# Attention scores as four-head products on 64-row halves of TensorE, and fewer masked copies of K

## The diff under test

Scores are made per group of 64 partitions: K has four slots, each masked by the partition's head within its 64. A product contracts over 64 rows, gives four heads (128 columns), and the two row halves write two adjacent PSUM banks. GpSimd makes three slots and ScalarE one; VectorE makes none. The second factor of the score scaling and the first two blocks of V's spreading become one tensor-tensor operation each over wider patterns. To free a bank, the small statistics products share one of the two score banks, with waits for it, and TensorE's `within` steps move ahead of the scores.

```diff
+RG, RH = 2, NH // QG // 2
+RK = RH * HD
-DVE_HEADS, POOL_HEADS = 2, 5
+POOL_HEADS = 3
-PE_WITHIN = {1: "s1 d2", 4: "d3", 5: "s2", 8: "s3"}
+PE_WITHIN = {1: "d2", 2: "s1", 5: "d3", 6: "s2", 9: "s3"}
-PE_ROUND = "project_qk+1 turn+2 turn_probs-2 score+0 project_v+0 mix-2 within"
+PE_ROUND = "project_qk+1 turn+2 turn_probs-2 within score+0 project_v+0 mix-2"
-DVE_ROUND = "mask_dve+1 attend-3 within scale+0 spread_v+0"
+DVE_ROUND = "attend-3 within scale+0 spread_v+0"
-        KX = [carve([QG, HG, P]) for _ in range(AB - 1)]
+        KX = [carve([QG, RH, P]) for _ in range(AB)]
...
-        psS = PS[5]
-        psPT = PS[6][:, :].rearrange("p (g n) -> p g n", g=G)
+        psPT = PS[2][:, :].rearrange("p (g n) -> p g n", g=G)
...
             def score(t, u):
...
-                for j in range(BPT):
-                    r = slice(j * PADN, (j + 1) * PADN)
-                    for g in range(QG):
-                        last = mm(psS[r, g * HG * PADN:(g + 1) * HG * PADN], QK[u][:, 0, g, r], KX[u][:, g, :, r], start=True, stop=True)
+                for g in range(QG):
+                    for i in range(RG):
+                        rows_i = slice(i * RK, (i + 1) * RK)
+                        for j in range(BPT):
+                            r = slice(j * PADN, (j + 1) * PADN)
+                            last = mm(psPair[r, i, g * RH * PADN:(g + 1) * RH * PADN], QK[u][rows_i, 0, g, r], KX[u][rows_i, g, :, r],
+                                      start=True, stop=True)
                 last.then_inc(s_scored, 1)
...
-                for h in range(DVE_HEADS, DVE_HEADS + POOL_HEADS):
-                    last = pool.tensor_scalar(KX[u][:, :, h, :], QK[u][:, 1], CO[:, C_HEAD + h:C_HEAD + h + 1], 0.0, ALU.mult, ALU.add)
+                for h in range(POOL_HEADS):
+                    last = pool.tensor_scalar(KX[u][:, :, h, :], QK[u][:, 1], CO[:, C_SLOTMASK + h:C_SLOTMASK + h + 1], 0.0, ALU.mult, ALU.add)
...
-            def mask_dve(t, u):
-                dve.wait_ge(s_qk_taken, t + 1)
-                free(dve, s_scored, t - 2)
-                shape = [P, QG, DVE_HEADS, P]
-                v.tensor_tensor(KX[u][:, :, 0:DVE_HEADS, :], QK[u][:, 1].unsqueeze(2).to_broadcast(shape),
-                                const(C_HEAD, DVE_HEADS).unsqueeze(1).unsqueeze(3).to_broadcast(shape), ALU.mult).then_inc(s_k_masked_dve, 1)
...
-                for j in range(BPT // 2):
-                    last = v.tensor_scalar(VX[u][:, j, :, 0:GD], psV[j].rearrange("p (g c) -> p g c", g=G),
-                                           SREP[:, bass.ds(t * BPT + j, 1)], None, ALU.mult)
-                last.then_inc(s_v_spread, 1)
+                half = BPT // 2
+                v.tensor_tensor(VX[u][:, 0:half, :, 0:GD], PS[3][:, :].rearrange("p (j g c) -> p j g c", j=half, g=G),
+                                SREP[:, t * BPT:t * BPT + half].unsqueeze(2).unsqueeze(3).to_broadcast([P, half, G, GD]),
+                                ALU.mult).then_inc(s_v_spread, 1)
```

More of the change, by code:

```diff
@@ L42 @@
 C_HMASK = C_ROW + P
-C_HEAD = C_HMASK + GD
-C_MHALF = C_HEAD + HG
+C_MHALF = C_HMASK + GD
 C_ALL = C_MHALF + QT
@@ L69, in constants @@
     c[:, C_MHALF:C_MHALF + QT] = -0.5
-    c[:, C_HEAD:C_HEAD + HG] = p[:, None] // HD == np.arange(HG)
     return c
@@ L92 @@
 POOL_START = "a0 c0 a1 e0 c1".split()
-PE_WITHIN = {1: "s1 d2", 4: "d3", 5: "s2", 8: "s3"}
+PE_WITHIN = {1: "d2", 2: "s1", 5: "d3", 6: "s2", 9: "s3"}
 ACT_WITHIN = {-1: "f1", 0: "g1", 3: "f2", 4: "g2", 6: "f3", 7: "g3"}
-DVE_WITHIN = {-2: "e1", -1: "f1 a2", 0: "g1 b2 c2", 1: "h1 s1 d2", 2: "r1 e2 a3", 3: "f2 b3 c3", 4: "g2 d3", 5: "h2 s2 e3", 6: "r2 f3",
+DVE_WITHIN = {-2: "e1", -1: "f1 a2", 0: "g1 b2 c2", 1: "h1 s1 d2", 2: "e2 r1 a3", 3: "f2 b3 c3", 4: "g2 d3", 5: "e3 h2 s2", 6: "r2 f3",
               7: "g3", 8: "h3 s3", 9: "r3"}
@@ L201, in build @@
         ROWS = carve([3, D])
-        AW_at = at[0]
         AW = carve([4, KC * D])
@@ L206, in build @@
         QK = [carve([2, QG, P]) for _ in range(AB)]
-        KX = [carve([QG, HG, P]) for _ in range(AB - 1)]
-        KX.append(W2flat[:, AW_at:AW_at + QG * HG * P].rearrange("p (a b c) -> p a b c", a=QG, b=HG))
-        assert QG * HG * P <= 4 * KC * D
+        KX = [carve([QG, RH, P]) for _ in range(AB)]
         SALL = carve([AB, G * GH, PADN])
@@ L260, in build @@
         Y = sb("Y", [P, 2, D])
-        PS = [ctx.enter_context(nc.psum_tensor(f"PS{i}", [P, 512], f32)) for i in range(8)]
+        PS = [ctx.enter_context(nc.psum_tensor(f"PS{i}", [P, 512], f32)) for i in range(5)]
+        psPair = ctx.enter_context(nc.psum_tensor("PS5", [P, 2, 512], f32))
+        PS += [psPair[:, r, :] for r in range(2)] + [ctx.enter_context(nc.psum_tensor("PS7", [P, 512], f32))]
         psT = PS[0][:, 0:KC * P].rearrange("p (k n) -> p k n", k=KC)
@@ L272, in build @@
         psA = PS[7][:, 0:G * (GD + GH)].rearrange("p (g c) -> p g c", g=G)
[L273 to L277, removed]
+        psE = [PS[i][:, 0:D] for i in (1, 6, 0, 7)]
+        psVar = [PS[2][:, 0:QT]] * 3 + [PS[5][:, 256:256 + QT]]
+        psAbs = PS[5][:, 256:260]
+        psRep = PS[5][:, 256:256 + QT * BPT]
+        psSame = PS[5][:, 384:384 + QT * PADN]
         WB = H[:, :, :].rearrange("p t d -> p (t d)").rearrange("p (u k h) -> p u k h", u=2, k=KC)
@@ L309, in build @@
         s_k_masked_act = sem("k_masked_act")
-        s_k_masked_dve = sem("k_masked_dve")
         s_k_masked_pool = sem("k_masked_pool")
@@ L443, in batch_mean @@
                 mm(ps[q], const(C_MEAN, P), SM[:, row, QT * q:QT * (q + 1)], start=True, stop=True).then_inc(s_batch_means, 1)
+            scores_next = [0]
+            scores_bank = []
             def batch_var(q):
@@ L448, in batch_var @@
                 if q == 3:
-                    pe.wait_ge(s_scales_read, 4)
+                    free(pe, s_s_scaled, scores_next[0])
+                    scores_bank.append((s_var["batch"], 4))
                 batch_mean(psVar, q)
@@ L457, in scale_layouts @@
                 free(pe, s_scales_read, 2 * q)
+                free(pe, s_s_scaled, scores_next[0])
+                scores_bank.append((s_scales_read, 2 * q + 2))
                 mm(psRep, const(C_REP, P), DV[:, QT * q:QT * (q + 1), :].rearrange("p t b -> p (t b)"), start=True, stop=True)
@@ L499, in score @@
                 pe.wait_ge(s_k_masked_act, t + 1)
-                pe.wait_ge(s_k_masked_dve, t + 1)
                 pe.wait_ge(s_k_masked_pool, t + 1)
                 free(pe, s_s_scaled, t)
-                for j in range(BPT):
-                    r = slice(j * PADN, (j + 1) * PADN)
-                    for g in range(QG):
-                        last = mm(psS[r, g * HG * PADN:(g + 1) * HG * PADN], QK[u][:, 0, g, r], KX[u][:, g, :, r], start=True, stop=True)
+                for used in scores_bank:
+                    pe.wait_ge(*used)
+                scores_bank.clear()
+                scores_next[0] = t + 1
+                for g in range(QG):
[5 more added lines that the diff above has]
+                                      start=True, stop=True)
                 last.then_inc(s_scored, 1)
@@ L514, in turn_probs @@
                 for g in range(G):
-                    last = nc.tensor.transpose(psPT[:, g, :], S[u][:, g * GH:(g + 1) * GH, :].rearrange("p h n -> p (h n)"), const(C_IDENT, P))
+                    at = (g % RG * QG + g // RG) * GH
+                    last = nc.tensor.transpose(psPT[:, g, :], S[u][:, at:at + GH, :].rearrange("p h n -> p (h n)"), const(C_IDENT, P))
                 last.then_inc(s_p_turned, 1)
@@ L702, in take_qk @@
                 free(act, s_k_masked_act, t - 2)
-                free(act, s_k_masked_dve, t - 2)
                 nc.scalar.activation(QK[u], psQK, ACT.Copy).then_inc(s_qk_taken, 1)
@@ L708, in mask_act @@
                 free(act, s_scored, t - 2)
-                for h in range(DVE_HEADS + POOL_HEADS, HG):
-                    last = nc.scalar.activation(KX[u][:, :, h, :], QK[u][:, 1], ACT.Copy, scale=CO[:, C_HEAD + h:C_HEAD + h + 1])
+                for h in range(POOL_HEADS, RH):
+                    last = nc.scalar.activation(KX[u][:, :, h, :], QK[u][:, 1], ACT.Copy, scale=CO[:, C_SLOTMASK + h:C_SLOTMASK + h + 1])
                 last.then_inc(s_k_masked_act, 1)
@@ L1035, in scale_scores @@
                 free(dve, s_p_turned, t - 2)
-                v.tensor_tensor(S[u][:, :, 0:NP], psS[:, :].rearrange("p (h n) -> p h n", n=PADN)[:, :, 0:NP],
-                                SIG[:, bass.ds(t, 1), 0:NP].to_broadcast([P, G * GH, NP]), ALU.mult).then_inc(s_s_scaled, 1)
+                v.tensor_tensor(S[u][:, :, 0:NP].rearrange("p (i h) n -> p i h n", i=RG),
+                                psPair[:, :, 0:QG * RH * PADN].rearrange("p i (h n) -> p i h n", n=PADN)[:, :, :, 0:NP],
+                                SIG[:, t, 0:NP].unsqueeze(1).unsqueeze(1).to_broadcast([P, RG, QG * RH, NP]), ALU.mult).then_inc(s_s_scaled, 1)
                 dve.wait_ge(s_s_scaled, t + 1)
@@ L1068, in _ @@
```

(2 more changed lines are left out.)

## The program it belongs to

```python
# NH = 16 heads of HD = 16 features; bitlinear norms over a whole sequence and quantises
q = _bitlinear(x, w_q).reshape(bsz, seq_len, NH, HD).transpose(0, 2, 1, 3)
k = _bitlinear(x, w_k).reshape(bsz, seq_len, NH, HD).transpose(0, 2, 1, 3)
v = _bitlinear(x, w_v).reshape(bsz, seq_len, NH, HD).transpose(0, 2, 1, 3)
scores = jnp.einsum('bhqd,bhkd->bhqk', q, k) * SCALE
attn = jax.nn.softmax(scores, axis=-1)
out = jnp.einsum('bhqk,bhkd->bhqd', attn, v)
```

## Baseline

| | before |
|---|---|
| median of 3 runs | 535.25 us (534.23 to 537.23) |
| profiled execution | 533.4 us, span 531.5 us |
| TensorE busy | 429.1 us (81% of the span) |
| VectorE busy | 265.2 us (50%) |
| ScalarE, GpSimd busy | 180.9 us, 244.1 us |
| attention rounds | from about 50 to 146 us of the span |
| one round late in attention | 4.12 us (mixing starts at 126.52, 130.63, 134.75 us) |
| score matmuls, line 506 | 256 instructions, 21.6 us busy, 460 ns each |
| mixing matmuls, line 526 | 512 instructions, 24.0 us busy, 231 ns each |
| K masks of GpSimd, line 785 | 80 instructions, 44.9 us busy, 578 ns each |

### One profiled run, no edit

One profiled execution on the slowest core, in us unless ns is written; L12 is line 12 of the kernel. 1 busy time (PEld: TensorE's weight loads), 2 busy tenths in 40 slices (PEclk: granted clock), 3 DMA queues, 4 the chain that ended last, 5 costly groups with the idle time before them and its releaser, 6 DMA issues.

```text
span 531.5 us, 11767 instructions
## 1 busy us (share of the span) xinstructions
PE 429.1 (81%) x3808; PEld 384.1 (72%) x3809; DVE 265.2 (50%) x704; ACT 180.9 (34%) x521; POOL 244.1 (46%) x295
## 2 busy tenths in 40 slices
PE   5986476979941468028999999999999999999991
PEld 4875354767731257017999999999999999999991
DVE  1797999898886872893222333222333222333210
ACT  1003445677617222000333323333323333323330
POOL 1033585778614210084255554455554455554422
PEclk9998567899965566558999999999999999999996
DMA  8549700000063125910021212221211211211210
GB/s 315 160 130 410 297 2 4 1 3 4 2 217 101 39 81 151 313 39 21 23 41 21 37 28 39 39 39 23 37 30 34 39 36 30 35 35 33 31 17 0
DMA packets 25179, 39.05 MB, mean 73 GB/s; under 512 B 3229, under 2 KB 19229, under 8 KB 24893
## 3 DMA queue, kind: packets, MB, share of 16 engines
q1 hardware_dynamic: 18044, 29.85, 16.6%
q0 software_dynamic: 7104, 8.79, 9.5%
HBM read 30.64 MB, written 8.91 MB: 74 GB/s over the span
## 4 chain that ended last, share of the span: by engine, by line
PE 63%; DVE 24%; issue 5%; ACT 3%; POOL 3%; DMA 1%; SPq 0%; DVEq 0%; POOLq 0%; ACTq 0%
PE PS L620 25%; PE PS L628 23%; DVE ST L888 4%; PE PS L431 2%; PE PS L526 2%; PE PS L574 2%; PE PS L609 2%; DVE SM L922 2%; DVE H L981 1%; PE PS L481 1%; PE PS L506 1%; ACT W L704 1%; POOL X L827 1%; PE PS L598 1%; ACT X L670 1%
## 5 line engine op out<-in xcount | busy, mean ns | idle before, releaser
L620 PEld LDWEIGHTS PS<-XGT,H 128*128 128x128 f32 x1184 | 137.9, 192 | 3.4 <-issue 1.6
L620 PE MATMUL PS<-XGT,H 128*128 128x128 f32 x1184 | 138.3, 275 | 1.2 <-ACT XGT L746 1.2
L845 POOL DMA_INDIRECT out<-Y,SIDX x37 | 85.4, 2307 | 106.0 <-issue 85.0
L1211 DVE TENSOR_TENSOR Y<-PS,B 128x256 f32<-128x256 f32 x37 | 15.7, 424 | 165.5 <-PE PS L628 165.5
L746 ACT ACTIVATE XGT<-PS 128x256 f32<-128x256 f32 x37 | 14.2, 383 | 189.5 <-PE PS L609 189.5
L628 PE MATMUL PS<-W,HT 128*128 x304 | 68.8, 379 | 0.0
L628 PE MATMUL PS<-W,QI 128*128 x288 | 65.1, 379 | 0.0
L628 PEld LDWEIGHTS PS<-W,HT 128*128 128x128 f32 x304 | 56.4, 190 | 6.9
L1219 DVE COPY H<-W 128x2048 f32 x37 | 45.3, 1227 | 31.5 <-PE PS L620 19.7
L628 PEld LDWEIGHTS PS<-W,QI 128*128 128x128 f32 x288 | 53.3, 190 | 6.5
L810 POOL TENSOR_TENSOR SM<-SM,CO 128x4 f32<-128x4 f32 x20 | 21.3, 1069 | 77.4 <-DVE SM L895 77.4
(11 more groups left out here) (161 smaller groups left out, 540.1 us busy)
## 6 DMA issues: line engine op xcount, KB each, us to landing
W<-in_w SPq DMA_DIRECT2D x16, 1024.0 KB, 11.3
W<-in_xp SPq DMA_DIRECT2D x16, 320.0 KB, 2.9
normed_rows<-X SPq DMA_DIRECT2D x4, 512.0 KB, 3.0
out<-H SPq DMA_DIRECT2D x4, 480.0 KB, 7.5
W<-in_attn_w SPq DMA_DIRECT2D x1, 1024.0 KB, 10.0
B<-in_b SPq DMA_DIRECT2D x1, 1024.0 KB, 19.7
W<-in_wt SPq DMA_DIRECT2D x1, 640.0 KB, 3.8
XG<-normed_rows,SIDX POOLq DMA_INDIRECT x37, 2.8
```

Source lines behind the costliest of these rows:

```text
L620: last = mm(psH[u][half][:, h, :], WB[:, u, k, c:c + P], XGT[:, u, k, :], start=k == 0, stop=k == KC - 1)
L845: pool.indirect_dma_start(out_rows, bass.IndirectOffsetOnAxis(ap=SIDX[:, 1, u:u + 1], axis=0), Y[:, u, :], None, bounds_check=B * NP - 1, ...
```

## Expected

The prediction took VectorE to bound the first ten or so attention rounds and a ring through TensorE, ScalarE and VectorE the last five. Gains of 7.5 us less 1 us lost made about 6.5 us: 529 us, range 525 to 534.5.

## Timing with the edit

Change in run time: -1.6%.

The changed kernel took 527.18 us (median of 4 runs, 526.41 to 528.16) against 536.05 us for the kernel before in the same comparison (also 4 runs). The ratio is 0.9839, with a 95% interval of 0.9803 to 0.9874: 8.9 us less. The profiled execution took 526.4 us, with a span of 524.5 us. That of the kernel before had 531.5 us, so the two profiles that are set side by side here differ by 7.0 us.

A forecast was written before the change was run, and what follows sets the result against it.

The forecast's parts named there:

- both its halves: VectorE in attention: the mask's 0.69 us, 16 times, and its wait for ScalarE's copy, 8.1 us over 11 rounds, both go.
- VectorE's relief: Attention: about 0.87 us a round back, counted as 6.5 us over ten rounds, plus about 1 us of removed waits.
- TensorE's own work is the bound: Last five attention rounds: TensorE busy 19.34 of 21.00 us, its work 3.86 us of the 4.12 us round.
- TensorE's scores: Attention: 32 loads for 16, 1.25 us if priced alike; 0.4 us more per round, 1 us lost over the last five.
- the other case: Last five attention rounds: if the two row halves load side by side, these rounds gain 0.3 us instead; no chance given.
- the new order and the shared bank: TensorE's small products in attention: the prediction's sum has no term for their move or for sharing the score bank.
- The feared way to the other side: Attention: serial loads, drains, doubled at half clock; TensorE bounds all 16 rounds at 0.8 us more: 540 us; slower given 0.11.

## Review

### Why the prediction came near, with two of its terms wrong

The forecast was 529 us, 525 to 534.5, and faster; measured were 527.2 us. The direction and its main reason hold. That the number came so near is partly luck: two terms of the sum were wrong and one was missing, and they offset each other.

**The main cause is that VectorE no longer masks K.** With only that operation and its wait left out of the kernel before, it took 524.1 us, 11.5 us less (ratio 0.9785). With the operation and its wait put back into the changed kernel, the time rose from 527.2 to 542.8 us. The prediction named this cause and both its halves: 0.69 us of work 16 times, and VectorE standing behind ScalarE's copy of q and k while the attend step (the division of the mixed values by their sums), which frees the bank for mixing, queued behind it. With the operation put back but not its wait, the kernel took 534.9 us, 7.7 us more than the changed one. That is no clean price of the work: started without its wait, the operation ran beside one of GpSimd's and took 1.06 us on average instead of 0.73, 17.0 us in all. Both halves count, then, and their shares are not shown.

**Step that was too small: VectorE's relief.** The prediction took 6.5 us for the work (the mask and the merged spread of V, three quarters of it over ten rounds) and 1 us for the waits, 7.5 us in all. With the mask alone left out of the old kernel it was 11.5 us. GpSimd's two masks and the split spread of V came to another 2.3 us, measured in the changed kernel with VectorE's mask in place, and that isn't clear of the noise. What was mis-sized is the early rounds. Up to the seventh tile's attend step the kernel before made 11 masks, about 8 us, and waited 4.7 us ahead of them for ScalarE; without them that step came 10.4 us sooner (107.31 against 117.71 us). In the late rounds the prediction was right that TensorE's own work is the bound, 3.86 us a round: each round had 1.46 us of mask and wait (0.69 and 0.77), and only 0.27 us came back, from 4.12 to 3.85 us.

**Step that failed: TensorE's scores.** The prediction counted 32 weight loads at 0.04 us each, read off two kinds of products over 128 rows, and so 0.4 us more of TensorE a round and 1 us lost. The loads of the 64-row products took 0.40 us for 32, where the 128-row ones took 0.61 us for 16. That the two halves might load side by side was named as the other case, with 0.3 us a round gained, and the trace goes that way. It goes beyond it, since two halves side by side at the old price would take about 0.6 us (16 times 0.038); why each load is three times as fast is not shown. The Trainium skill's page "TensorEngine Tiling (Array Packing)", section "Key Properties", says that tiles operate independently and can load weights and multiply in parallel; the traces agree in direction, with 0.013 us a load for halves against 0.038 us for loads over all 128 rows. The loop order isn't the reason: with the column group in the outer loop the 32 loads took 0.45 us. With the old form of products put into the changed kernel it took 530.2 us. So the scores gave about 3.0 us instead of costing 1 us. In the late rounds only 0.09 of each 0.28 us saved came through, since ScalarE's 3.05 us of work and its 0.71 us of waiting for the q/k projection now make a round of 3.75 us.

**Step that was missing: the new order and the shared bank.** The prediction treated the move of TensorE's small products ahead of the scores, and the bank they now share with them, as free. They aren't. That order alone, in the kernel before, made it 4.5 us slower (539.7 against 535.3 us; ratio 1.0085); with the waits of the shared bank besides, 10.2 us slower (ratio 1.0191). The mechanism is a handover in both directions within one round. TensorE may not start the scores until VectorE has finished its statistics (8.12 us of waiting in the second round), and VectorE, which is the bound there, then has nothing to do until the scores arrive (1.85 us, and 2.64 us for the scale products). Before, TensorE waited only 5.00 us there and made the scores while VectorE was at its norms. With the one variance product of that round back behind the scores, the changed kernel took 524.8 us, 2.4 us less, and those scores started 4.2 us sooner. A part of the 8.9 us gained is thus missing that the mask's removal had earned: the kernel before with nothing but the mask left out, which still has five masks on GpSimd, the split spread and the long scores, is 3 us faster than the change (524.1 against 527.2 us, and 138.27 against 141.54 us for the start of the last attend step).

The pieces don't add up, and they shouldn't. Relief of VectorE is worth 11.5 us in the old order and 15.6 us in the new one. The likely reason, not tested by itself, is that a VectorE that is late with its statistics holds up the scores only in the new one: with the mask put back TensorE waits 9.9 us there instead of 8.1 us. TensorE's granted clock may add to it, as from 92 to 100 us it was 0.50 with the mask put back, 1.00 without, and 0.70 in the kernel before. What the order and the bank cost once the mask is gone wasn't measured as a whole, only the 2.4 us of the one product. The further small items, GpSimd's masks against the merged spread, were measured together and stay unseparated.

The feared way to the other side, serial loads and a drain at each change between 64 and 128 rows, did not come: V's loads start 0.20 us behind the last score load. The Trainium skill's page "TensorEngine Tiling (Array Packing)", section "Key Properties", says that a change of tiling mode drains TensorE. The traces fit that, with a small price: before the change, with loads of 128 rows x 32 columns on both sides, the same gap was 0.06 us.

### What to carry to other kernels

An operation that waits for another engine costs its own time and that of all that queues behind it: look at which step stands second in an in-order engine, and whether some third engine needs it. Where the waiting engine is itself the bound of a stage, count most of the work and the wait; where another engine is close behind, count only up to that engine's own round (here 0.27 of 1.46 us). When a change moves small steps ahead of a large product, or lets them share its bank, follow the waits in both directions within one round; a busy engine that hands over and waits for the answer loses its overlap. In the kernel before that cost 10.2 us, where the shorter product gave 3.0 us. And when work is put back to price it, look at how long the operation takes there: it may not be the length that was taken out.

### What the runs showed of the hardware

Float32 weight loads of 64 rows x 32 columns, in two row halves, passed at 0.40 us for 32, three times as fast each as those of 128 rows x 32 columns (0.61 us for 16, 1.29 us for 32). V's bf16 loads behind them, unchanged by the edit, took 0.30 instead of 0.59 us for 32; with the 256-column products put back they took 0.59 us again. One V spread of 512 elements took 0.68 us where two of 256 took 0.87 us together. A VectorE tensor-tensor operation of 512 float32 elements a partition between two SBUF operands took 0.69 us (median, 16 cases); in the kernel where it ran beside a tensor-tensor operation of GpSimd, 14 of 16 took 1.11 or 1.12 us.
